# Buffers at multiples of 64 bytes, one block for two, and wider steps in a graph network of four layers

### What is the reference?

```python
h = relu(layernorm(x)); x = x + L0(h)   # A_hat @ h, @W1.T + b1, batchnorm, relu, @W2.T + b2, batchnorm
h = relu(layernorm(x)); x = x + L1(h)   # twice relu(adj @ (h @ Wg + bg)); then for p = 1..4 an LSTM
                                        # over windows of p nodes, whose last state replaces a node
h = relu(layernorm(x)); x = x + L2(h)   # fc, then 8 Euler steps of a diffusion on the graph
h = relu(layernorm(x)); x = x + L3(h)   # three graph convolutions with adj * adj
```

### Which lines change?

Four things. (1) `sb` puts every buffer at a multiple of 64 bytes, with a 32-byte filler where the stack stands at an odd multiple of 32. (2) The blocks of W2's product and of the second batch norm become one; the last two batches of W2's product are taken out of PSUM by ScalarE in place of VectorE; layer 1's first aggregation (12 matmuls into bank 4) is issued ahead of the last quad of transposes, and the next block starts with its split. (3) The LSTM's spans carry a list of group sizes: for p = 3 it is 3, 3, 2 batches per stream in place of four groups of 2, and GpSimd's work beside p = 3 is packed into 18 slots for 24. (4) In layer 2 the product with Ms_lo leaves out the last block of 128 columns for k = KB - 1.

```diff
+        UNIT, LINE = 32, 64
+
         def sb(ctx, name, shape, dt=f32, side=None):
+
+            at = nc.sbuf_top // UNIT * UNIT if side == "right" else -(-nc.sbuf_base // UNIT) * UNIT
+            if at % LINE:
+                ctx.enter_context(nc.sbuf_tensor(name + "_line", [P, UNIT // 4], f32, side=side))
             return ctx.enter_context(nc.sbuf_tensor(name, shape, dt, side=side))
...
+                for b in range(B):
+                    bn1(b)
+                    if b == 2:
+                        power_out(0)
+                for b in range(B - LATE, B):
+                    act.wait_ge(s_w2, b + 1)
+                    nc.scalar.activation(H1[:, 0, b], bank[b % 4][:], ACT.Identity, bias=col("b2")).then_inc(s_olate, 1)
...
+                pe.sem_inc(s_t, 4)
+                pe.wait_ge(s_jhi, 1)
+                power_tile(1)
+                turned(0)
+                power_tile(2)
+                turned(1)
+                pe.wait_ge(s_pow2, 1)
+                power_tile(3)
+                turned(2)
+                pe.wait_ge(s_jlo, NT)
+                pe.wait_ge(ln.ready[0], 2)
+                aggregate(bank[4][:], HN[0], AT).then_inc(s_a1, 1)
+                turned(3)
...
-                agg1(0, 0)
+                pe.sem_inc(s_a1, 1)
                 agg1(0, 1)
...
                 ln_taken(act, ln)
+                agg1_hi(0, 0, 4)
                 ln_std(act, ln, 1)
                 ln_apply(act, ln, 0, 1)
-                agg1_hi(0, 0)
+                agg1_hi(0, 1)
                 ln_apply(act, ln, 1, 1)
-                agg1_hi(0, 1)
...
                 ln_taken(dve, ln)
+                agg1_lo(0, 0, 4)
                 ln_stats(dve, ln, 1)
                 ln_rstd(dve, ln, 1)
-                agg1_lo(0, 0)
                 agg1_lo(0, 1)
...
-                self.CB = {1: 1, 2: 2, 3: 2, 4: 4}[p]
-                self.CC = self.CB * self.W
-                self.ITERS = B // self.CB // 2
+                self.sizes = {1: [1] * 8, 2: [2] * 4, 3: [3, 3, 2], 4: [4, 4]}[p]
+                assert 2 * sum(self.sizes) == B
+                self.ITERS = len(self.sizes)
...
+                        out = bank[6 + t % 2][:, 0:KI * D]
                         for k in range(KB):
-                            last = products(bank[6 + t % 2][:, 0:KI * D], (Y[s][k][0][:, cols], Y[s][k][1][:, cols]),
-                                            (Ms[0][:, k].rearrange("p i d -> p (i d)"), Ms[1][:, k].rearrange("p i d -> p (i d)")),
-                                            k == 0, k == KB - 1)
+                            m_hi, m_lo = (part[:, k].rearrange("p i d -> p (i d)") for part in Ms)
+
+                            rounded = (KI - 1 if k == KB - 1 else KI) * D
+                            nc.tensor.matmul(out, Y[s][k][0][:, cols], m_hi, start=(k == 0), stop=False)
+                            nc.tensor.matmul(out[:, 0:rounded], Y[s][k][0][:, cols], m_lo[:, 0:rounded], start=False, stop=False)
+                            last = nc.tensor.matmul(out, Y[s][k][1][:, cols], m_hi, start=False, stop=(k == KB - 1))
                         last.then_inc(s_w, 1)
```

More of the change, by code:

```diff
@@ L627, in graph_stack_kernel @@
             Y1 = [sb(c, f"Y1_{s}", [P, C1, N]) for s in range(4)]
-            s_mv = sem(c, "bn1_mv_ready")
-            s_std = sem(c, "bn1_std_ready")
-            s_sc = sem(c, "bn1_scale_ready")
+            Y2 = [y[:, 0] for y in Y1]
+            s_mv = [sem(c, f"bn{n}_mv_ready") for n in (1, 2)]
+            s_std = [sem(c, f"bn{n}_std_ready") for n in (1, 2)]
+            s_sc = [sem(c, f"bn{n}_scale_ready") for n in (1, 2)]
             s_y = sem(c, "bn1_applied")
@@ L633, in graph_stack_kernel @@
             s_o = sem(c, "out2_ready")
+            s_st2 = sem(c, "bn2_stats_ready")
+            s_olate = sem(c, "late_out2_ready")
             s_jhi = sem(c, "matrix_hi_ready")
-            s_pow = sem(c, "first_P_squared_tile_done")
+            s_jlo = sem(c, "matrix_lo_ready")
+            s_pow = sem(c, "P_squared_tile_done")
+            s_pow2 = sem(c, "first_P_squared_tile_copied")
+            s_y2 = sem(c, "bn2_applied")
+            s_t = sem(c, "bn2_transposed")
+            s_x = sem(c, "l0_x_added")
+            s_a1 = sem(c, "l1_first_batch_aggregated")
+            ln = LN(c, "first_l1")
+            LATE = 2
             block = c.enter_context(nc.Block())
@@ L640, in _ @@
             def _(act):
-                act.wait_ge(s_mv, 1)
-                nc.scalar.activation(bn_std[:, 0:C1], bn[:, 0:C1, 1], ACT.Sqrt, bias=eps_col[:]).then_inc(s_std, 1)
-                act.wait_ge(s_sc, 4)
+                act.wait_ge(s_mv[0], 1)
+                nc.scalar.activation(bn_std[:, 0:C1], bn[:, 0:C1, 1], ACT.Sqrt, bias=eps_col[:]).then_inc(s_std[0], 1)
+                act.wait_ge(s_sc[0], 4)
                 def bn1(b):
@@ L650, in bn1 @@
                                              bias=bn_shift[:, h:h + 1], scale=bn_scale[:, h:h + 1]).then_inc(s_y, 1)
[L652 to L722, removed]
@@ L727, in normed @@
                         act.wait_ge(s_t, b + 1)
-                        nc.scalar.activation(Y2[s][:], H1[:, 0, b], ACT.Identity,
-                                             bias=bn_shift[:, C1:C1 + 1], scale=bn_scale[:, C1:C1 + 1]).then_inc(s_y, 1)
+                        nc.scalar.activation(Y2[s], H1[:, 0, b], ACT.Identity,
+                                             bias=bn_shift[:, C1:C1 + 1], scale=bn_scale[:, C1:C1 + 1]).then_inc(s_y2, 1)
                 def power_out(u):
-                    act.wait_ge(s_pow, u)
-                    nc.scalar.activation(P2f[:, u], bank[4 + u][:], ACT.Copy)
+                    act.wait_ge(s_pow, u + 1)
+                    nc.scalar.activation(P2f[:, u], bank[7 if u == 0 else 4 + u][:], ACT.Copy).then_inc(s_pow2, 1)
+                for b in range(B):
[5 more added lines that the diff above has]
+                    nc.scalar.activation(H1[:, 0, b], bank[b % 4][:], ACT.Identity, bias=col("b2")).then_inc(s_olate, 1)
+                act.wait_ge(s_mv[1], 1)
+                nc.scalar.activation(bn_std[:, C1:C1 + 1], bn[:, C1, 1:2], ACT.Sqrt, bias=eps_col[:]).then_inc(s_std[1], 1)
+                act.wait_ge(s_sc[1], 4)
                 normed(0)
@@ L747, in _ @@
             def _(pool):
+                pool.wait_ge(s_sc[0], 4)
+                nc.gpsimd.tensor_copy(PTf[:], PT_first[:]).then_inc(s_jhi, 1)
+                pool.wait_ge(s_pow, 1)
+                pool.wait_ge(s_jhi, 1)
+                for u in range(NT):
+                    nc.gpsimd.tensor_copy(AT[0][:, u], AT_raw[:, u]).then_inc(s_jhi, 1)
+                    pool.wait_ge(s_jhi, u + 2)
+                    nc.gpsimd.tensor_tensor(AT[1][:, u], AT_raw[:, u], as_f32(AT[0][:, u]), ALU.subtract).then_inc(s_jlo, 1)
                 ln_split(pool, ln, 0, 0)
@@ L753, in power_tile, with turned @@
                 def power_tile(u):
+                    PT_of = PT_first if u == 0 else PTf
                     for k in range(NT):
-                        last = nc.tensor.matmul(bank[4 + u][:], Pn[:, k, u * P:(u + 1) * P], PTf[:, k], start=(k == 0), stop=(k == NT - 1))
+                        last = nc.tensor.matmul(bank[7 if u == 0 else 4 + u][:], Pn[:, k, u * P:(u + 1) * P], PT_of[:, k],
+                                                start=(k == 0), stop=(k == NT - 1))
                     last.then_inc(s_pow, 1)
[L758 to L761, removed]
+                def turned(i):
                     for s in range(4):
                         b = 4 * i + s
-                        pe.wait_ge(s_y, b + 1)
+                        pe.wait_ge(s_y2, b + 1)
                         pe.wait_ge(s_x, b + 1)
@@ L768, in _ @@
                         last.then_inc(s_t, 1)
+                power_tile(0)
+                for b in range(B):
+                    if b >= 4:
+                        pe.wait_ge(s_o, b - 3)
+                    for h in range(C1):
+                        pe.wait_ge(s_y, C1 * b + h + 1)
+                        last = nc.tensor.matmul(bank[b % 4][:], W2T[:, h], Y1[b % 4][:, h], start=(h == 0), stop=(h == C1 - 1))
+                    last.then_inc(s_w2, 1)
+                pe.sem_inc(s_t, 4)
@@ L773, in _ @@
[L773 to L779, removed]
@@ L780, in _, with scale_and_shift @@
-                dve.wait_ge(s_sc, 3)
-                nc.vector.tensor_tensor(bn_shift[:, C1:C1 + 1], col("be2"), bn_shift[:, C1:C1 + 1], ALU.subtract).then_inc(s_sc, 1)
+                def scale_and_shift(n, hs, g, be):
+                    dve.wait_ge(s_std[n], 1)
+                    nc.vector.reciprocal(bn_rstd[:, hs], bn_std[:, hs]).then_inc(s_sc[n], 1)
+                    dve.wait_ge(s_sc[n], 1)
+                    nc.vector.tensor_tensor(bn_scale[:, hs], bn_rstd[:, hs], g, ALU.mult).then_inc(s_sc[n], 1)
+                    dve.wait_ge(s_sc[n], 2)
```

(75 more changed lines are left out.)

### What did one profiled run look like?

How to read it: one execution, slowest core, us unless ns; L and a number is a source line. 1 busy time by engine, 2 the same in 40 slices (tenths; PEclk the granted TensorE clock), 3 DMA queues, 4 the chain that set the end, 5 groups by cost and what they waited for, 6 DMA issues and landing times. The chain is left out here.

```text
span 1185.9 us, 16182 instructions
## 1 busy us (share of the span) xinstructions
PE 1156.3 (97%) x5486; PEld 954.4 (80%) x5486; DVE 657.1 (55%) x1519; ACT 568.1 (48%) x1069; POOL 413.8 (35%) x451
## 2 busy tenths in 40 slices
PE   8999899999999999998999999999999999999998
PEld 7784478877877998776988889888788888888886
DVE  5867767765566777767554534545343443443332
ACT  5878545537877676655322312312344244243231
POOL 4763122297658996507511112214301001010000
PEclk8999999999999999999999999999999999999999
DMA  8000000000000000000000000000000100100001
GB/s 338 1 1 1 0 1 0 0 1 1 1 1 1 1 1 1 1 1 36 1 1 0 0 0 0 0 1 32 1 1 1 36 0 0 35 0 9 27 1 36
DMA packets 11958, 16.82 MB, mean 14 GB/s; under 512 B 769, under 2 KB 9730, under 8 KB 11010
## 3 DMA queue, kind: packets, MB, share of 16 engines
q1 hardware_dynamic: 11618, 15.99, 3.8%
q10 hardware_dynamic: 288, 0.16, 0.0%
HBM read 11.95 MB, written 4.19 MB: 14 GB/s over the span
## 5 line engine op out<-in xcount | busy, mean ns | idle before, releaser
L180 POOL CAST HN_hi<-XN 128x512 fp32r<-128x512 f32 x62 | 38.0, 613 | 525.8 <-ACT XN L172 387.3
L1255 ACT ACTIVATE bank<-bank,lstm_bias 128x512 f32<-128x512 f32 (+1 forms) x180 | 108.5, 609 | 38.9 <-PE bank L58 37.6
L172 ACT ACTIVATE XN<-X,shift,rstd 128x128 f32 (+1 forms) x256 | 104.8, 483 | 5.9 <-DVE shift L164 5.7
L182 POOL TENSOR_TENSOR HN_lo<-XN,HN_hi 128x512 fp32r<-128x512 f32 x62 | 80.8, 1304 | 5.0
L56 PE MATMUL bank<-lstm_x_hi,WihT_hi 128*128 128x512 f32 (+1 forms) x208 | 78.9, 379 | 2.4 <-DVE lstm_hs_lo L1309 1.7
L1140 POOL TENSOR_TENSOR lstm_x_lo<-H,lstm_x_hi 128x512 fp32r<-128x512 f32 (+1 forms) x60 | 76.1, 1269 | 4.9
L58 PE MATMUL bank<-lstm_x_hi,WihT_lo 128*128 128x512 f32 (+1 forms) x208 | 76.5, 368 | 0.0
L57 PE MATMUL bank<-lstm_x_lo,WihT_hi 128*128 128x512 f32 (+1 forms) x208 | 76.5, 368 | 0.0
L1967 DVE SCALAR_TENSOR_TENSOR H_lo<-bank,H_hi 128x512 fp32r<-128x512 f32 x64 | 44.3, 692 | 43.1 <-ACT H_hi L1897 43.0
L1665 DVE TENSOR_TENSOR H<-bank,bias_w 128x384 f32<-128x384 f32 x64 | 35.7, 558 | 57.8 <-PE bank L58 57.8
L1536 ACT ACTIVATE Z_hi<-H 128x512 fp32r<-128x512 f32 x16 | 10.1, 633 | 113.9 <-DVE H L1665 113.9
(11 more groups left out here) (320 smaller groups left out, 3385.2 us busy)
## 6 DMA issues: line engine op xcount, KB each, us to landing
out_dram<-X SPq DMA_DIRECT2D x16, 256.0 KB, 2.3
X<-x_dram SPq DMA_DIRECT2D x3, 1024.0 KB, 11.2
H<-adj_dram SPq DMA_DIRECT2D x4, 256.0 KB, 4.5
X<-x_dram SPq DMA_DIRECT2D x2, 512.0 KB, 7.3
AT_raw<-adjT_dram SPq DMA_DIRECT2D x1, 1024.0 KB, 15.1
adj<-adj_dram SPq DMA_DIRECT2D x1, 1024.0 KB, 17.0
Wih_raw<-L_WihT_dram SPq DMA_DIRECT2D x1, 1024.0 KB, 18.9
adj<-adjT_dram SPq DMA_DIRECT2D x1, 1024.0 KB, 4.9
```

What stands on the lines that cost most here:

```text
L172: last = nc.scalar.activation(XN[s][:, t], X[:, bass.ds(2 * of + s, 1), t].rearrange("p a f -> p (a f)"), ACT.Relu, bias=shift[:, s, t:t + ...
L182: eng.tensor_tensor(HN[s][1][:], XN[s][:], as_f32(HN[s][0][:]), ALU.subtract).then_inc(ln.ready[s], 1)
L1255: nc.scalar.activation(out[:, 0:w.CC], bank[4 * s + g][:, 0:w.CC], ACT.Tanh if g == G_ else ACT.Sigmoid, bias=lstm_bias[:, 4 * (w.p - 1) + ...
```

### What were the times without the change?

| what | value |
|---|---|
| median of 3 runs | 1189.49 us (1188.83 to 1190.69) |
| the profiled execution | 1187.71 us, its span 1185.9 us |
| busy in the span: TensorE | 1156.3 us (97%) |
| VectorE, ScalarE, GpSimd | 657.1, 568.1, 413.8 us |
| 0 to 102 us (layer 0's first stage, W2's first batches) | TensorE busy 95.29 us |
| 125 to 148.5 us (second batch norm) | TensorE busy 18.41 us |
| 271 to 468 us (most of the LSTM) | TensorE busy 193.31 us |

### Did it help?

The kernel now needs 0.83% less time.

The changed kernel takes 1180.14 us (median of 4 runs, 1178.65 to 1180.53). The kernel before takes 1189.79 us in the runs beside it (1188.83 to 1190.69). The ratio is 0.9917, with a 95% interval of 0.9902 to 0.9932: 9.65 us less. The profiled execution took 1179.98 us, 1187.71 before.

The account below looks back on a forecast made before the run. TensorE, busy 97% of the span, was taken to set the time by its matmuls' pace and the work taken off its queue. 1189.5 - 11 - 3.4 - 2.5 = 1172.6 us; predicted 1173 us, range 1167 to 1183.

Parts of the forecast that it names:

- Three terms: The forecast's gains: 11 us from buffer alignment, 3.4 from Ms_lo's last column block, 2.5 from p = 3 in 3+3+2.
- a fourth: The merged block of W2's product and second batch norm, counted as 0.
- The alignment: About 1,980 matmuls of 512 columns with operands at 32-byte offsets win 6.5 ns each: 12.9 us, counted as 11.
- The merged block: At layer 1's start: removes about 3 us of idle TensorE, but delays the next pair's layer norm; counted as 0.
- Ms_lo's last columns: Layer 2's Ms_lo product: 64 matmuls shrink from 384 to 256 columns, at most 60 ns each; 3.4 us less.
- p = 3 in three groups: LSTM: 114 of 456 matmuls go at some 12 ns fixed cost, 1.4 us, plus about 1 us of waits; 2.5 us.
- The way to slower (1193 us): Offset not the cause; wider p = 3 steps wait for cell chain and GpSimd's split, later layer norm; slower 0.02.

### Why was the prediction right in direction and range, and its sum too low?

The forecast was 1173 us, 1167 to 1183; 1180.14 was measured. Three terms were to give -17 us and a fourth nothing; together they gave -9.65. The range of 10 us above the sum held two misses, an alignment that gave 4.5 to 6.6 us less than forecast and a merged block that cost 3.5, neither of which the forecast had foreseen.

**The main cause of the gain: TensorE, busy 97% of the span, had less to do, and nothing else became the limit.** Its busy time fell from 1156.3 to 1145.0 us, by shorter steps of its products at the new buffer places, 64 narrower matmuls and fewer, wider ones in the LSTM. Step by step: with the 64-byte alignment alone the kernel took 1185.32 us against 1189.69, 4.4 less (6.5 by the profiles' spans). With the LSTM's p = 3 in three groups and the narrower Ms_lo product as well it took 1176.6, another 8.7, of which 6.9 are seen in the stretches of the two; the rest goes with the granted clock, which differed between the runs. With the merged block, which completes the change, 1180.14: 3.5 given back.

**The alignment was forecast at -11 us and gave 4.4 to 6.5: its reason was wrong.** The step was that a 512-column product takes 395 to 397 ns in place of 389 because its buffer stands 32 bytes off a multiple of 64, and that 1,980 matmuls would win 6.5 ns each. With every buffer put at an odd multiple of 32 bytes the kernel took 1184.45 us: the same gain, with nothing aligned. And layer 3's product of S3 with WqT, both at odd multiples of 32 in the kernel before, already had steps of 227 ns from start to start. What counts, as far as these runs go, is how far apart the moving operand and the weights lie. At 32 beyond a multiple of 256 bytes a step is 234 ns, at 64 beyond about 229, at 192 beyond 234, at a multiple of 256 it is 227. The change moved WqT, PT, H2 and the LSTM's operands to 64 beyond: 3 to 5 ns won, WqT's group at 392 ns where 389 is to be had. It moved layer 0's 288 matmuls to 192 beyond: nothing won, 234 ns before and behind. With every larger buffer at a multiple of 256 the kernel before took 1176.94 us, 13.5 less, and those layer-0 steps went to 227 ns. So the forecast sized the whole effect about right and gave it to an alignment that reaches half of it.

The Trainium skill ("SBUF — State Buffer", section "Who interferes with whom") gives TensorE two read ports, one for the moving operand and one for the weights, independent of each other. The steps of one shape here, 227 or 234 ns by the places of the two operands, don't agree with full independence, if it is the distance of these two that counts, as the runs suggest; the measurement decides.

**The merged block was forecast at 0 and costs 3.5 us.** The step was that the hoisted aggregation takes away idle time of TensorE and that the split put ahead of the next pair's layer norm gives it back as a wait. The wait is there: VectorE begins the statistics only behind AG_lo, at 150.67 us, and TensorE waits 4.20 us for HN_lo. The wait is a little longer than the gain: from the end of W2's product to the start of layer 1's third aggregation 32.03 us, 31.04 before. What the forecast left out is the clock. It was granted at 1.2 GHz right behind the wait, the 12 matmuls took 4.61 us for 2.98, and the third aggregation ended 2.6 us later against the end of W2's product than before. With 36 transposes of the identity put into the wait the clock stayed at 2.4 GHz there, and that stretch was 1.6 us shorter (35.05 us for 36.64). That kernel took 1176.71 us, 3.4 less, but 1.7 of it is another fall of the clock, at 533 us, which its profile lacks; the transposes are not shown to be the reason. Of the 3.5 us, 2.65 are seen at layer 1's beginning. The remaining 0.9 isn't settled: all four runs of the change had a mean granted clock of 0.993, all four with the two blocks and the aggregation put back as they were 0.996, and the profile of the latter lacks the fall at 533 us; but the kernel before shows such a fall as well once its buffers are moved, so it can't be put down to the merged block. Nor does the fall at 93 us (1.7 us) belong to it: it stays with the blocks put back, and no part of the forecast had it.

**Ms_lo's last columns were forecast at -3.4 us and gave 4.05.** The forecast took 60 ns for 128 columns as the most that one matmul could win, by the slope from 340 to 512 columns, and counted 53. The steps of the 64 matmuls went from 175 to 117 ns: 58 each, 3.7 us. The slope held, and the caution was not needed.

**p = 3 in three groups was forecast at -2.5 us and gave 2.4 against the kernel before, 2.9 with the alignment equal. That the sum came out is luck.** The step was 12 ns of fixed cost for each of the 114 matmuls that went, 1.4 us, and 1 us of waits. The fixed cost didn't come back: three regular steps of 340 columns took 459 ns before, two of 510 take 460. Against the kernel before the gain is almost all waits, the time by which single steps were longer than the regular one: 26 of them, 5.2 us in sum, became 10 and 2.9 us.

**The way to slower (1193 us) did not come:** it had the offset not be the cause, wider steps of p = 3 that wait for their own cell chain, and a later layer norm. The offset isn't the cause, but the buffers moved to better distances all the same; the layer norm was later; and p = 3 waited less, not longer.

### What carries over to other kernels?

When groups of one matmul shape differ by some nanoseconds, compare the places of both operands before choosing an alignment: here one rule, larger buffers at multiples of 256 bytes, was worth 13.5 us alone, more than the whole change's 9.65. Work hoisted ahead of a block brings nothing when its follow-up (here the split of AG) is queued ahead of the chain that the block waits for. Read the granted clock behind a new wait of TensorE: here the wait put the next product 1.0 us back and the half clock behind it cost 1.6, which 36 transposes of no use, put into the wait, saved. And a gain in a median belongs to an edit only as far as the edited place shows it: of those 3.4 us, half lay elsewhere.

### What did the runs show of the hardware that was not expected?

- Steps of 512 columns, from start to start, by how far apart the allocation puts the two operands: 227 ns at a multiple of 256 bytes (AT with HN, U with W2s, S3 with WqT); 226 to 232 at 64 beyond; 234 at 32 and at 192 beyond; 231 to 238 at 96 beyond. Layer 2's two Z buffers show it side by side with the same P3T: in the kernel before the one at a multiple of 256 has mean steps of 227 ns and the other, 96 beyond, 233; with the 64-byte alignment, where the other is 64 beyond, 227 and 229; with all larger buffers at multiples of 256, 227 both.
- The rule isn't complete: P2T with HN, a multiple of 256 apart in every kernel, begins its 12 matmuls at 224 to 236 ns in the kernel before and in the aligned one and reaches 226 or 227 towards their end, and PT with HN, which comes first behind transposes, does so even where both stand at multiples of 256. Moving all buffers of the aligned kernel by 32 bytes changed no median step of 512 columns by more than 2 ns, so it is places against one another that count; the distance of the two operands alone isn't isolated from the distance to other buffers.
- Not every shape follows: most of p = 3's 340-column steps went from 153 to between 154 and 157 ns with the 64-byte alignment, and its stretch grew by 0.5 us.
- The granted clock fell to 1.2 GHz at boundaries between stages, at 1.7 us each, in some kernels and not in others with about the same idle time ahead (1.84 to 1.85 us at 93 us, 1.95 to 1.98 at 533 us). The changed kernel has the fall at both, the kernel before at neither, the changed kernel with its blocks put back as two at 93 us alone, and the changed kernel with the layer norm's statistics ahead of AG's split at neither. What decides it stays open.
